# One transformer kernel: picked experts in the third feed-forward, another order in two cross-attentions, three score banks in two self-attentions

## The diff under test

In the feed-forward of the third layer the router also writes the two picked expert numbers of each batch and their weights, and `batch_experts` takes the place of `experts`: eight pairs of batch and picked expert, each over that batch's 256 tokens, with all eight weight sets resident and each read from DRAM by its number. In the cross-attentions of the third and fourth layer the query-key products of three of the four head groups are made after the first query, the second unit's queries and the values come later, one early item uses another bank, and the reciprocals of a unit start two ticks earlier and two ticks apart where there are no projected values (with them: as before). In the self-attentions the scores have three banks and run three heads ahead; the two outputs of the values share one bank.

```diff
--- before.py
+++ after.py
@@ -1059,18 +1059,21 @@
     def keys(t):
         return P if t < CT - 1 else LAST
 
-    misc = [(-1, "Q", u, k) for u in range(2) for k in range(2)]
+    NORM, EVERY = (8, 1) if values else (6, 2)
+    misc = [(-1, "Q", 0, 0), (-1, "Q", 0, 1), (3, "Q", 1, 0), (5, "Q", 1, 1)]
     if values:
-        misc += [(2 * k + 1, "V", 0, k) for k in range(len(VG))]
+        misc += [(2 * k + 7, "V", 0, k) for k in range(4)]
     misc += [(15, "M", 0, 0)]
+    if values:
+        misc += [(2 * k + 9, "V", 0, k) for k in range(4, len(VG))]
     for f in range(U + 1):
         at = (f + 1) * TICKS
         if f + 2 < U:
             misc += [(at + 2, "Q", f + 2, 0), (at + 2.5, "Q", f + 2, 1)]
         if f >= 1:
-            misc.append((at + 8, "N", f - 1, 0))
+            misc.append((at + NORM, "N", f - 1, 0))
         if f + 1 < U:
-            misc.append((at + 14, "M", f + 1, 0))
+            misc.append((at + 15, "M", f + 1, 0))
         if values and f % 2 == 0 and f + 2 < U:
             misc += [(at + 18 + 2 * k, "V", f // 2 + 1, k) for k in range(4)]
...
@@ -1079,9 +1082,9 @@
     for m in misc:
         by_act.append(by_act[-1] + (m[1] in "QV"))
         by_dve.append(by_dve[-1] + (m[1] == "Q"))
-    END = (U + 1) * TICKS + 12
+    END = (U + 1) * TICKS + 14
     block_at = {(u + 1) * TICKS + 2 * PB[k][1] + 2: (u, k) for u in range(U) for k in range(NB)}
-    recip_at = {(u + 2) * TICKS + 9 + k: (u, k) for u in range(U) for k in range(NR)}
+    recip_at = {(u + 2) * TICKS + NORM + 1 + EVERY * k: (u, k) for u in range(U) for k in range(NR)}
 
     def block_of(tile):
         u, t = tile // CT, tile % CT
@@ -1115,8 +1118,8 @@
         rz = sb("rz", [P, ZW])
         p_s = [g.bank[0], g.bank[1], g.bank[2]]
         p_st = [g.bank[3], g.bank[4], g.bank[5]]
+        p_pair = [g.bank[0], g.bank[4], g.bank[5], g.bank[3], g.bank[4], g.bank[5]]
         p_z = g.bank[6][:, 0:ZW]
-        p_x = g.bank[7]
         names = ["ctx_in0", "ctx_in1", "consts", "w_split", "pair_mm", "pair_sb", "misc_mm", "evac_done", "q_low", "s_mm", "max_done", "negm_done",
                  "fold_done", "st_mm", "exp_done", "pv_done", "added", "recip_done", "y_done"]
         with stage(nc, name, *names) as (
@@ -1131,9 +1134,13 @@
 
                 return (slice(j * 32, j * 32 + 32), slice(j, j + 1)) if values else (slice(j * CC, j * CC + CC), slice(j, 4, 2))
 
+            def room(n):
+
+                return p_st[0] if n == 1 else g.bank[7]
+
             def misc_free(eng, n):
 
-                if n >= 1:
+                if n >= 2:
                     _, kind, u, _ = misc[n - 1]
                     if kind == "Q":
                         eng.wait_ge(q_low, by_dve[n])
@@ -1179,21 +1186,21 @@
             @block.tensor
             def _(pe):
                 g.early.ready(pe)
-                for n in range(4):
+
+                def pair(n):
                     for k in range(4):
                         h = 4 * n + k
-                        mm = nc.tensor.matmul(g.bank[n][:, k * CC:(k + 1) * CC], w["wqk"][:, h, 0:C], w["wqk"][:, h, C:C + CC], start=True, stop=True)
+                        mm = nc.tensor.matmul(p_pair[n][:, k * CC:(k + 1) * CC], w["wqk"][:, h, 0:C], w["wqk"][:, h, C:C + CC], start=True, stop=True)
                     mm.then_inc(pair_mm, 1)
-                if not values:
-                    for n in range(2):
-                        for k in range(8):
-                            h = 8 * n + k
-                            mm = nc.tensor.matmul(g.bank[4 + n][h % 2 * CC:h % 2 * CC + CC, k // 2 * C:(k // 2 + 1) * C], w["wvT"][:, h, :], w["wo"][:, h, :],
-                                                  start=True, stop=True, skip_group_check=True)
-                        mm.then_inc(pair_mm, 1)
-                pe.wait_ge(w_split, NSPLIT)
-                pe.wait_ge(pair_sb, NPAIR)
-                pe.wait_ge(consts, 4)
+
+                def pair_out(n):
+                    for k in range(8):
+                        h = 8 * n + k
+                        mm = nc.tensor.matmul(p_pair[4 + n][h % 2 * CC:h % 2 * CC + CC, k // 2 * C:(k // 2 + 1) * C], w["wvT"][:, h, :], w["wo"][:, h, :],
+                                              start=True, stop=True, skip_group_check=True)
+                    mm.then_inc(pair_mm, 1)
+                pair(0)
+                pe.wait_ge(pair_sb, 2)
                 m_at = 0
...
@@ -1271,6 +1279,18 @@
                                          hi_lo[u // NG % 2][:, C0[c]:C0[c] + CW[c]], start=True, stop=True,
                                          skip_group_check=True).then_inc(s_mm, 1)
                         s_at += 1
+                    if tick == 0:
+                        pe.wait_ge(q_low, 2)
+                        for n in range(1, 4):
+                            pair(n)
+                    if tick == 2:
+                        pe.wait_ge(w_split, NSPLIT)
+                        pe.wait_ge(consts, 4)
+                        if not values:
+                            for n in range(2):
+                                pe.wait_ge(pair_sb, 2 * n + 4)
+                                pair_out(n)
+                        pe.wait_ge(pair_sb, NPAIR)
                     while m_at < len(misc) and misc[m_at][0] <= tick:
                         project(m_at)
                         m_at += 1
...
@@ -1450,10 +1476,10 @@
         zs = [sb(f"zs{s}", [P, T]) for s in range(2)]
         sums = [sb(f"sums{s}", [P, QT, UH]) for s in range(4)]
         rl = [sb(f"rl{s}", [P, QT, UH]) for s in range(2)]
-        p_s = [g.bank[0], g.bank[1]]
+        p_s = [g.bank[0], g.bank[1], g.bank[5]]
         p_t = [g.bank[3], g.bank[4]]
         p_z = g.bank[2][:, 0:T]
-        p_b = g.bank[5][:, 0:QT * P]
+        p_b = g.bank[2][:, T:T + QT * P]
         p_x = [g.bank[6], g.bank[7]]
         names = ["consts", "w_scaled", "item_mm", "hi_done", "lo_done", "v_done", "qk_in0", "qk_in1", "qk_in2", "qk_in3", "qk_in4", "qk_in5", "qk_in6", "qk_in7", "s_mm", "max_done",
                  "exp_done", "t_mm", "pt_done", "pv_mm", "zs_done", "back_mm", "recip_done", "y_done", "zeroed", "q_done"]
@@ -1553,15 +1579,15 @@
                         pe.wait_ge(q_done, 8 * (gr + 1))
                     else:
                         pe.wait_ge(qk_in[gr % 2][j], 96 * (gr // 2 + 1))
-                    after(pe, exp_done, i - 1)
+                    after(pe, exp_done, i - 2)
                     for q in range(QT):
                         keys = P if causal and q == 0 else T
-                        o = p_s[i % 2][:, q * T:q * T + keys]
+                        o = p_s[i % 3][:, q * T:q * T + keys]
                         rhs = K[gr % 2][:, b * T:b * T + keys] if bands else K[gr % 2][0:R, j, b * T:b * T + keys]
                         mm = nc.tensor.matmul(o, Q[gr % 2][0:R, j, b * T + q * P:b * T + (q + 1) * P], rhs, start=True, stop=not causal,
...
@@ -1578,7 +1604,7 @@
                     turned(pe, u * UH + UH - 1)
                     if gr == 0:
                         pe.wait_ge(v_done, v_upto[v_at[2 * b + 1] + 1])
-                    after(pe, zs_done, u)
+                    after(pe, y_done, u)
                     for n, (t, ks, qs) in enumerate(sums_in):
                         for j in range(UH):
                             h = gr * UH + j
@@ -1589,16 +1615,15 @@
 
                 def back(u):
                     pe.wait_ge(zs_done, u + 1)
-                    after(pe, y_done, u)
                     for q in range(QT):
                         mm = nc.tensor.transpose(p_b[:, q * P:(q + 1) * P], zs[u % 2][:, q * P:(q + 1) * P], g.ident[:])
                     mm.then_inc(back_mm, 1)
 
-                for i in range(-3, NH + 3):
+                for i in range(-4, NH + 3):
                     if 0 <= i < NH:
                         turn(i)
-                    if 0 <= i + 2 < NH:
-                        scores(i + 2)
+                    if 0 <= i + 3 < NH:
+                        scores(i + 3)
                     if i >= UH and i % UH == 0:
                         values(i // UH - 1)
                     if i >= UH and i % UH == 2:
...
@@ -1638,7 +1663,7 @@
                             after(act, y_done, i // UH - 3)
                         for q in range(QT):
                             keys = P if causal and q == 0 else T
-                            ins = nc.scalar.activation(PH[i % 3][:, q, 0:keys], p_s[i % 2][:, q * T:q * T + keys], ACT.Exp,
+                            ins = nc.scalar.activation(PH[i % 3][:, q, 0:keys], p_s[i % 3][:, q * T:q * T + keys], ACT.Exp,
                                                        bias=negm[i % 4][:, q:q + 1], accum_out=sums[i // UH % 4][:, q, i % UH:i % UH + 1])
                         ins.then_inc(exp_done, 1)
                     while m_at < len(items) and items[m_at][0] <= i - 1:
...
@@ -1717,8 +1742,8 @@
                     while m_at < len(items) and items[m_at][0] <= i - 1:
```

(114 more changed lines are left out.)

## The computation

```python
x = x + _L0_xattn_ref(_layernorm(x, axis=-1), ctx_512, ...)   # self-attention, causal, and cross-attention
x = x + _L0_ffn_ref(...)
x = x + _L1_xattn_ref(...)
x = x + _L1_ffn_ref(...)
x = x + _L2_xattn_ref(...)   # self-attention, then cross-attention, 16 heads
x = x + _L2_ffn_ref(...)
x = x + _L3_xattn_ref(...)   # cross-attention, 16 heads
x = x + _L3_ffn_ref(...)

# attention, per batch and head
a = jax.nn.softmax(jnp.einsum('bhsd,bhtd->bhst', q, k) * D ** (-0.5), axis=-1)
o = jnp.einsum('bhst,bhtd->bhsd', a, v)

# feed-forward of the third layer: the router looks at the mean of a batch
rw = jax.nn.softmax(x.mean(axis=1) @ Wr + br, axis=-1)
rw_tok = jnp.repeat(rw, s, axis=0)
tk_w, tk_i = jax.lax.top_k(rw_tok, 2)
tk_w = jax.nn.softmax(tk_w, axis=-1)
h = jax.nn.gelu(jnp.einsum('nd,edf->enf', x_flat, W1) + b1[:, None, :], approximate=False)
expert_out = jnp.einsum('enf,efd->end', h, W2) + b2[:, None, :]
out = sum of the two picked experts, weighted with tk_w
```

## Baseline

| | |
|---|---|
| time, median of 3 runs | 2758.88 us (2758.82 to 2760.91) |
| the profiled execution's own time | 2760.9 us |
| its span | 2759.1 us |
| TensorE matmul / VectorE / ScalarE / GpSimd busy | 80% / 54% / 45% / 45% |
| granted TensorE clock, mean | 0.876 |

### Profiler output for the unedited kernel

One profiled execution on the slowest core, in us unless ns is written; L12 is line 12 of the kernel. 1 busy time (PEld: TensorE's weight loads), 2 busy tenths in 40 slices (PEclk: granted clock), 3 DMA queues, 4 the chain that ended last, 5 costly groups with the idle time before them and its releaser, 6 DMA issues. The chain is left out here.

```text
span 2759.1 us, 37994 instructions
## 1 busy us (share of the span) xinstructions
PE 2197.5 (80%) x13092; PEld 1479.2 (54%) x13092; DVE 1489.8 (54%) x3426; ACT 1251.5 (45%) x2593; POOL 1229.7 (45%) x639
## 2 busy tenths in 40 slices
PE   2768999996966566418999999649789999999967
PEld 1545666654545344316776777336565555555446
DVE  2665777773454577465666666141355556565422
ACT  2553777772233255113666666314234444454412
POOL 1526455520012000012999999700017777777730
PEclk8896999997977798757999999869869999999978
DMA  6000000000140052241000000001110000000010
GB/s 197 1 25 12 1 13 1 1 1 6 40 155 3 24 133 51 45 147 36 1 19 1 19 2 1 5 10 45 42 48 1 20 6 1 25 1 1 1 51 19
DMA packets 54335, 83.54 MB, mean 30 GB/s; under 512 B 30348, under 2 KB 38428, under 8 KB 52464
## 3 DMA queue, kind: packets, MB, share of 16 engines
q1 hardware_dynamic: 54160, 81.30, 10.1%
HBM read 48.05 MB, written 20.64 MB: 25 GB/s over the span
## 5 line engine op out<-in xcount | busy, mean ns | idle before, releaser
L1176 POOL TENSOR_TENSOR l3cross_acc<-l3cross_PT,l3cross_acc 128x1024 f32<-128x1024 f32 (+1 forms) x176 | 417.2, 2371 | 92.2 <-ACT l3cross_PT L1326 68.3
L1176 POOL TENSOR_TENSOR l2cross_acc<-l2cross_PT,l2cross_acc 128x1024 f32<-128x1024 f32 (+1 forms) x176 | 419.3, 2382 | 25.5 <-ACT l2cross_PT L1326 0.4
L1373 DVE TENSOR_REDUCE l3cross_mx<-bank 128x1 f32<-128x400 f32 (+1 forms) x512 | 265.1, 562 | 137.7 <-PE bank L1270 130.3
L1326 ACT ACTIVATE l3cross_PT<-bank 128x512 f32<-128x512 f32 (+1 forms) x416 | 244.0, 599 | 197.7 <-PE bank L1260 186.3
L1006 DVE TENSOR_REDUCE l0cross_mx<-bank 128x1 f32<-128x400 f32 (+1 forms) x512 | 258.7, 564 | 127.9 <-PE bank L931 127.2
L1373 DVE TENSOR_REDUCE l2cross_mx<-bank 128x1 f32<-128x400 f32 (+1 forms) x512 | 268.1, 565 | 94.4 <-PE bank L1270 88.2
L1326 ACT ACTIVATE l2cross_PT<-bank 128x512 f32<-128x512 f32 (+1 forms) x416 | 244.0, 599 | 123.5 <-PE bank L1260 115.2
L974 ACT ACTIVATE l0cross_PT<-bank 128x512 f32<-128x512 f32 (+1 forms) x416 | 228.8, 605 | 109.8 <-PE bank L922 109.4
L1242 PE MATMUL bank<-l3cross_PT,l3cross_raw 128*64 128x512 f32 (+1 forms) x832 | 201.7, 638 | 1.1 <-ACT l3cross_PT L1326 0.7
L931 PE MATMUL bank<-l0cross_K,l0cross_Q 128*128 128x400 f32 (+1 forms) x512 | 184.0, 393 | 9.5 <-POOL l0cross_K L850 8.9
L1270 PE MATMUL bank<-l3cross_hi_lo,l3cross_Qh 128*128 128x400 f32 (+1 forms) x512 | 182.3, 397 | 11.1 <-DVE l3cross_mx L1373 10.9
(11 more groups left out here) (537 smaller groups left out, 4292.1 us busy)
## 6 DMA issues: line engine op xcount, KB each, us to landing
ctx_tok<-split_tok SPq DMA_DIRECT2D x4, 1248.0 KB
l1cross_tok<-ctx_tok SPq DMA_DIRECT2D x4, 1248.0 KB
ctx_tok<-l2split_tok SPq DMA_DIRECT2D x4, 1248.0 KB
l2self_Q<-l2self_HIQ SPq DMA_DIRECT2D x32, 128.0 KB, 2.5
l2self_K<-l2self_HIK SPq DMA_DIRECT2D x32, 128.0 KB, 2.5
ctx_hi_lo<-split_hi_lo SPq DMA_DIRECT2D x4, 801.0 KB
l0cross_hi_lo<-ctx_hi_lo SPq DMA_DIRECT2D x4, 801.0 KB, 4.4
l1cross_hi_lo<-ctx_hi_lo SPq DMA_DIRECT2D x4, 801.0 KB
```

The lines of the kernel that those rows point to most:

```text
L1176: nc.gpsimd.tensor_tensor(o[0:r, :, :], x, y, ALU.add).then_inc(added, 1)
L1326: nc.scalar.activation(PT[0:r, tile % NP, 2 * hp:2 * hp + 2, :].rearrange("p h q -> p (h q)"), p_st[n % 3][0:r, :], ACT.Exp, scale=scale). ...
L1373: nc.vector.tensor_reduce(mx[u % 2][:, j, a, c:c + 1], p_s[s_at % 3][:, 0:CW[c]], AX.X, ALU.max).then_inc(max_done, 1)
```

## Forecast, written ahead of the run

TensorE was taken to bound the dense experts and cross-attentions, no engine the self-attentions. 2759 - 83 (experts) - 28 (self-attentions) - 15 (reciprocals) - 8 (first scores) = 2625 us, range 2598 to 2660.

## Measured

Run time went down by 5.0%.

The changed kernel takes 2621.84 us (median of 4, 2618.05 to 2625.43) against 2758.85 us: ratio 0.9502, 95% interval 0.9485 to 0.9518. The profiled execution took 2625.4 us, its span is 2623.7 us, 135.4 us shorter than the span before.

The account below looks back on a forecast made before the run.

Parts of the forecast that it names:

- Picked experts: Third layer's feed-forward: a quarter of the matmul columns, 28.5 us of TensorE, stage about 36 us; about -83 us with router steps.
- loads by picked number come at 15 us each: Third layer's experts: eight loads, one after another at some 15 us instead of 2, take back the whole 120 us.
- The 2768 us named for that case: Whole kernel, strongest way to the other side: slow expert loads plus stalled heads, about 2768 us; slower was given 0.02.
- The stall at the shared bank: Self-attentions: the bank shared by the two outputs stalls the heads; part of the 2768 us case, no size of its own.
- Three heads in flight: Self-attentions: loop shared by three heads until VectorE limits; about 13 us first, 15 us second, some lost again, -28 us.
- Fourth cross-attention's order: Fourth layer's cross-attention: reciprocals started earlier and spread out take most of TensorE's 17.2 us wait for them, -15 us.
- Earlier first scores: Cross-attentions of third and fourth layer: earlier first scores give some 4 us in each, -8 us.

## Review

### Why the prediction came out near

The total was forecast at 2625 us and came at 2621.84. The main cause of the 137 us between the two medians is the third layer's feed-forward, which now computes only the two experts that each batch picked: 81.9 of the 135.4 us between the traces, and with the dense experts put back alone the kernel took 2706.59 us, by its ratio to the kernel before some 79 us more than the changed one. The terms, one by one:

- **Picked experts, forecast -83, measured -82.** The step was: TensorE is busy 114 of 123 us, a quarter of the columns leaves 28.5, and one load of about 4 us stays ahead. It held: first load to first matmul 4.04 us, TensorE busy 30.8 us, no wait for weights after the first. The 2.3 us above a quarter lie in the first 16 matmuls, which began at the half clock (6.15 us, where 16 later ones take two times 1.89). The fear that loads by picked number come at 15 us each was unfounded: a new pair's first load is issued every 2.1 to 2.4 us, faster than TensorE's 3.5 us for a pair. The 2768 us named for that case did not follow from its parts either: without the gains of the experts and of the heads the sum is 2736 us, and the 32 us more had no row. The stall at the shared bank that was to add to it is the wait of 3.7 us for the finished output in the third layer.
- **Three heads in flight, forecast -13 and -15, measured -12.5 in the first loop and -24.8 in the third layer's.** The step was: the loop of exponential, scores and maximum is shared by three heads in place of two until VectorE limits. That is shown for the third layer; in the first layer the third head shortens the loop too, but VectorE isn't seen to limit it. With the third bank but two heads in flight the third layer's loop took 118.9 us, as before the change (118.0); with three in flight 93.2, VectorE busy 89.6 of 95. In the first layer it took 107.4 us in place of 108.1, and 95.6 with three in flight; what limits that one now is open, as VectorE is busy for only 82.2 of 102 us. The term for the third layer was sized too small against its own rule: VectorE was busy 92 of 120 us, so a loop that runs until VectorE limits it can lose some 26 us, and 15 were given without a reason. The clock has a smaller part: in three other kernels with this same self-attention the loop took 96.2 to 96.6 us at a granted clock of 0.95, where it took 93.2 us at 0.99 here and 93.4 at 0.99 in a fourth. So some 3 of the 24.8 us go with the clock of this run, and 21 us came even at 0.95; how much of those is the rise from the 0.90 of the old loop was not taken apart. The forecast also left out a loss ahead of the loop: from the first query copied to the first exponential it now takes 19.7 us, 14.5 before, and 14.5 again with two heads in flight. The next group's key projection is issued behind the second head's scores, which wait for that head's copies, and the first exponential stands behind that projection on ScalarE. The rows of the changed kernel:

```profile
962.51 0.59 SPq L1517 DMA_DIRECT2D l2self_Q<-l2self_HIQ  x1
963.14 0.61 SPq L1517 DMA_DIRECT2D l2self_Q<-l2self_LOQ  x1
963.79 0.60 SPq L1517 DMA_DIRECT2D l2self_Q<-l2self_HIQ  x1
964.43 1.22 SPq L1517 DMA_DIRECT2D l2self_K<-l2self_HIK  x2
964.52 0.79 PE L1587 MATMUL bank<-l2self_K,l2self_Q 96*128 96x256 f32 x2 [3.51 <-DMA l2self_K<-l2self_LOK]
965.11 1.05 PE L1572 MATMUL bank<-l2a_kvn,l2a_l2self_wk 128*128 128x512 f32 x1
```

  Each head's six copies take some 3.8 us of issue, one straight behind the other. The Trainium skill, "Perfetto Trace Analysis", section "What "DMA-bound" means", describes an issuing queue that is solid with DMA slices as bound by making descriptors and not by moving data; the trace agrees so far as it shows slices of 0.6 us back to back. That the first head's exponential is held by the copies is read from the trace and was not tried by itself.
- **Fourth cross-attention's order, forecast -15, measured -13.2, by another way.** The step that failed: earlier and spread reciprocals take most of the 17.2 us that TensorE waited for them. The waits only fell to 13.7 us. The last reciprocal still stands two ticks ahead of the turned maxima (12 and 14 before, 13 and 15 now). The other 9.4 us, for which the forecast had no term, are TensorE's busy time, the same 2304 matmuls in 545.3 us in place of 554.7, at a clock of 0.97 in place of 0.95. Looked at by single microseconds, the loop has 10 stretches at half clock behind such stops where it had 14, three of these twice as long. That this term came within 2 us of its forecast is luck. The gain itself is not chance: with the old order put back the loop took 583.8 us again, and with the experts or the self-attentions put back it stayed at 570.7 and 570.4.
- **Earlier first scores, forecast -4 in each cross-attention, measured -3.3 ahead of the fourth layer's loop and -4.0 ahead of the third layer's.** The same stretches repeat in the six other kernels for the fourth layer, 2.8 to 3.3 us shorter than before; for the third they scatter from -1.3 to -4.6 us, and no kernel took the first scores back alone. The third layer's loop and what follows gave 5.0 us more that the sum did not have. With the turned maxima of that layer put back one tick, to 14, its loop took 478.0 us, as before the change (478.7), where the changed kernel and five others with tick 15 took 472.7 to 475.0: so most of it, 3 us or more, is that one tick, which the forecast gave nothing.
- **Unchanged stages ahead of the third layer moved by +4.5 us net, which no term had.** The matmuls that bring the second layer's experts down ran 36.5 us in the profiled run after the change and 29.6 us before. In four other kernels that are the same as the changed one up to and in this stage they took 29.1, 29.2, 31.8 and 36.6 us. In the changed kernel the clock was 0.50 from 878 to 894 us, where they begin. So this is scatter between runs, as large as that of the total (2618 to 2625 us), and not to be put down to the change; what sets it was not tried.

So that the total came within 4 us is in part luck: the third layer's loop gave 10 us more than forecast, and the start of its self-attention and the slower unchanged stage took about 12 back.

### What to carry to other kernels

Where no engine is full and one waits in each round, count the rounds in flight: one more was worth 21 to 25 us in one loop here, while the freed buffer without it was worth nothing. How far the loop can fall is the busy time of its next engine, and the forecast should go that far or say why not. Before small work on another engine is moved, compare that engine's load per step with the step: four reciprocals of 0.95 us one step apart made the loop 21 us longer than two steps apart from the same start, and moving the consumer only moved the stop to the next reader of the same result. Read a stage's busy time beside its clock: the same matmuls took 15.4 us less once the clock stayed up behind the stops, more than the 13.7 us that the stops themselves had cost. And read one trace's stage against the same stage in other kernels that leave it alone, since one of them moved here by 7 us with no edit.

### What the runs showed of the hardware that was not expected

In the fourth cross-attention of the changed kernel a stop of TensorE of 0.95 us, after full speed, is followed by some 3 us at half clock, and the same is seen behind 10 of the loop's 14 stops of this kind. With the turned maxima later there are stops of 1.16 us in the same loop, longer than those, and the clock stays at its upper level (1.00 over the loop). So the length of the stop alone does not decide; what the engine did around it differs, and these runs don't settle what counts. The Trainium skill, "TensorE: Matmul & The Clock Gate", section "A second HAM failure mode: psum-queue depth-cycling", says that short, frequent idles between groups of matmuls can make the clock swing between its two levels and cost throughput that way. The traces agree on the cost: 583.9, 570.7 and 563.8 us for the same 2304 matmuls at 0.95, 0.97 and 1.00. On the cause they go only part of the way: these stops are not frequent, one in a unit of some 36 us, and with the turned maxima later as many of them leave the clock where it is.
